# First expert of a mixture-of-experts block: its raw weights loaded two stages earlier, its first rows one barrier earlier, and its weight split shared out over three engines

## The chip, the cores and the metric

The kernel runs on one core of one Trainium2 chip. The metric is the device time of one execution, in microseconds. In the profile the engines are PE (TensorE, with its weight loads as PEld), DVE (VectorE), ACT (ScalarE), POOL (GpSimd) and SP (SyncE, which here only issues transfers).

## The reference

A tensor x of 4 x 2048 x 256 is layer-normed and goes through two branches: a linear-attention block with an MLP, whose result is s, and a causal-attention block with a mixture of experts, whose result g is passed through SiLU. The output is `x + s * silu(g)`. All is float32. The part that the change touches is the expert stage:

```python
ln2 = _layernorm(hidden_after_attn, ...).reshape(-1, H_)        # 8192 tokens x 256
top_p, top_i = jax.lax.top_k(softmax(ln2 @ router_weight.T), 2)  # 16 experts, 2 of them a token
cap = ceil(T * 2 / 16 * 1.25)                                    # 1280 rows an expert
buf = zeros((16, cap + 1, 256)).at[exp_idx, pos_c].add(ln2[tok] * keep)
h1 = gelu(einsum('ech,efh->ecf', buf, moe_w1))                   # 256 -> 512
h2 = einsum('ecf,ehf->ech', h1, moe_w2)                          # 512 -> 256
out_ent = h2[exp_idx, pos_c] * (gate * keep)
```

## The kernel before

The program is a chain of blocks. At the end of each, all five engines meet at a barrier. In order of time (from the span's start): a setup, the causal-attention front and the routing (to 389.8 us); `attend(0, scatters=True)`, the linear attention and MLP of batches 0 and 1, with the scattering of token rows to the experts' buffer as side work (389.9 to 953 us); the expert block (953.3 to about 1473 us); `attend(2, scatters=False)`, batches 2 and 3 with the joining of the branches as side work (to the end). Every block allocates its own SBUF tiles and gives them back at its end.

**The attention block, scattering.** Each engine has its own program, written as steps (`opening`, `first_loop`, `middle`, `second_loop`); what follows what on an engine is the order of the code, and engines wait for each other with semaphores. SP loads x in groups of four tiles of 128 tokens (`xa`, 512 KB a group) by `load_x`, and tiles of `ln2_d` into the two row buffers `lt` by `load_tile`. POOL first clears some tiles (`vn`, `nothing`, the pads of `lt`), then computes the inverse roots of the norms (`inverse_root`) and sends each `lt` tile to `buf_d` with two indirect transfers (`scatter`). The first norm of x runs SP, DVE (`xstats`, `xmv`), POOL (`xnorm`), ACT (`xnb`), PE (transpose, L1322), with nothing else to do for PE in the meantime. In the second loop SP also writes zeros over `picked_d`, 32 transfers of 512 KB from the tile `nothing` (`clear_picked`, L1030), and stores the branch's result `sout` to `s_d` (`store_s`, L1034), one tile of 128 rows at a time. SP's last acts in the block are waits: for the scatters, for the stores of `s_d` to have landed, and for the clears.

**The expert block.** 16 experts with 5 chunks of 256 rows each, 80 chunks in all. Products of float32 are made from a high and a low float32r part of each operand (`split_product`, L128 to L130, three matmuls for each pair). SP loads the chunk's rows (`rows_in`, L1720, three buffers). PE turns them (`turn_rows`, L1745); DVE (`rows_out`) copies two tag columns (`gate`, `home`, L1830 and L1831), scales the turned rows from PSUM (`rows_t`, L1835) and splits them (`rows_hi` L1840, `rows_lo` L1842). PE multiplies with the expert's up weights into PSUM; ACT makes two GELU copies (`hid`, `hid_hi`, L1731); DVE subtracts (`hid_lo`, L1863); PE multiplies with the down weights; DVE scales the result by the gate (`h2`, L1849); POOL sends it to `picked_d` (`send`, L1804). PE's order for chunk i is: turn the rows of i + 1, up product of i, down product of i - 1. DVE's is: `rows_out(i + 1)`, both halves of `hid_lo` of i, `result_out(i - 1)`.

The weights of expert x lie in `up_w[x % 2]` and `down_w[x % 2]` (512 KB each), loaded by POOL's queue (`load_weights`, L1787 and L1788). POOL splits them with four instructions (`split_weights`: up high, up low, down high, down low; L1797 and L1798), each of which counts up `weights_split`. At the start of the block POOL issues the loads of experts 0 and 1, splits expert 0, loads 2, splits 1, loads 3, and then sends and splits in turn. The up product of an expert waits for the second count of its four (`4 * x + 2`), the down product for the fourth.

Of the kernel before, what the change touches and what calls it, by code (L numbers as in the profile page):

```python
# [28 lines left out]
P = 128  # L29
# [104 lines left out]
def build(nc, a, out):  # L134
    nc.disable_value_cache = True
    ctx = ExitStack()
    with ctx:
# [754 lines left out]

        OPEN, LAG, FIRST_STEPS, SECOND_STEPS, LATE = 14, 18, BT + 5, BT + 6, 3
        X_BANK, QK_BANKS, V_BANKS, TURN_BANK, PHIK_BANK = 2, (6, 4), (5, 3), 7, 0

        def attend(first, scatters):
# [4 lines left out]
            with ExitStack() as mem:  # L901
# [106 lines left out]
                with nc.Block() as block:  # L1008
                    @block.sync
                    def _(sp):  # L1010
# [46 lines left out]
                        if scatters:  # L1057
# [52 lines left out]
                    def _(pool):  # L1110
# [63 lines left out]

                        flow(opening, first_loop, middle, second_loop)
# [506 lines left out]
        with ExitStack() as own:  # L1682
            CHUNK = 2 * P
            CHUNKS = CAP // CHUNK
            FC = FFN // P
            ROWS_AHEAD, H2_RING, TAG_RING = 3, 3, 6
            rows_in = [sb(f"rows_in{p}", [P, 2, ROW], F32, own) for p in range(ROWS_AHEAD)]
# [3 lines left out]
            up_w = [sb(f"up_w{p}", [P, HALVES, FFN], F32, own) for p in range(2)]  # L1691
            down_w = [sb(f"down_w{p}", [P, FC, E], F32, own) for p in range(2)]
# [7 lines left out]
            rows_loaded, weights_in = [sem(f"rows_loaded{p}") for p in range(ROWS_AHEAD)], [sem("weights_in0"), sem("weights_in1")]  # L1700
# [5 lines left out]
            rows_split, hid_split, weights_split = sem("e_rows_split"), sem("e_hid_split"), sem("weights_split")  # L1706
            N_CHUNKS = NX * CHUNKS

            def chunk_of(dram, i):

                return dram.rearrange("(t i p) e -> p t i e", p=P, i=2)[:, i]

            with nc.Block() as block:
                @block.sync
                def _(sp):
                    for i in range(N_CHUNKS):
                        p = i % ROWS_AHEAD
                        if i >= ROWS_AHEAD:
                            sp.wait_ge(tag_made, 2 * (i - ROWS_AHEAD + 1))
                        sp.dma_start(rows_in[p][:], chunk_of(buf_d, i)).then_inc(rows_loaded[p], 16)  # L1720

                @block.scalar
                def _(act):
                    for i in range(N_CHUNKS):
                        p = i % 2
                        for half in range(2):
                            act.wait_ge(e_up, 2 * i + half + 1)
                            if half == 0 and i >= 2:
                                act.wait_ge(e_down, i - 1)
                            for dst in (hid[p], hid_s[p][0]):  # L1730
                                act.activation(dst[:, 2 * half:2 * half + 2].rearrange("p f c -> p (f c)"),  # L1731
                                               bank[half][:], ACT.Gelu_apprx_tanh).then_inc(e_hid, 1)

                @block.tensor
                def _(pe):
# [13 lines left out]
                    def down(i):  # L1749
                        x, p = i // CHUNKS, i % 2  # L1750
                        if i >= 2:
                            pe.wait_ge(h2_made, i - 1)
                        pe.wait_ge(weights_split, 4 * x + 4)
                        pe.wait_ge(hid_split, 2 * i + 2)
                        for r in range(2):
                            mm = split_product(pe, bank[4 + p][:, r * E:(r + 1) * E],
                                               [[w[:, f, r * P:(r + 1) * P] for w in hid_s[p]] for f in range(FC)],
                                               [[w[:, f] for w in down_s[x % 2]] for f in range(FC)])
                        mm.then_inc(e_down, 1)

                    turn_rows(0)
                    for i in range(N_CHUNKS):
# [3 lines left out]
                        if i % CHUNKS == 0:  # L1766
                            pe.wait_ge(weights_split, 4 * x + 2)
# [14 lines left out]
                def _(pool):  # L1782
                    def load_weights(x):
                        odd = x % 2
                        if x >= 2:
                            pool.wait_ge(weights_split, 4 * (x - 1))
# [3 lines left out]
                    def split_weights(x):  # L1790
# [4 lines left out]
                        step = Chain(pool, weights_split, 4 * x)  # L1795
# [28 lines left out]
                def _(dve):  # L1824
# [27 lines left out]
                    rows_out(0)  # L1852
                    for i in range(N_CHUNKS):
# [13 lines left out]

        attend(2, scatters=False)
# [30 lines left out]
```

## Time and profile before

| | us |
|---|---|
| median of 3 runs | 2038.44 (2034.1 to 2043.3) |
| the profiled execution, whole | 2036.94 |
| its span, first to last instruction | 2035.2 |
| PE busy in the span | 1805.6 (89%) |
| DVE, POOL, ACT busy | 1370.6 (67%), 961.6 (47%), 818.9 (40%) |
| granted PE clock, mean | 0.951 of full |

The page of a profile gives each engine's busy time and where idle time was spent; the trace behind it can be asked for the instructions of one engine in one stretch, in order of time. A row of such an answer reads: start in us, duration in us, engine, line, operation, output<-inputs, shape, number of instructions merged, and in brackets the idle time of the engine just before with what ended it. Engine names with a q are an engine's queue issuing a transfer; the time of such a row is the issue, not the transfer.

### The profile page before, as it was taken

What the parts mean: (1) busy time and instruction counts of PE and PEld (TensorE: products, weight loads), DVE (VectorE), ACT (ScalarE), POOL (GpSimd) and SP (SyncE); (2) the same over time, 40 slices, a digit from 0 to 9 for tenths busy, and PEclk for the clock granted to TensorE, in tenths of its full rate; (3) what the DMA queues carried; (4) which work ended last, traced back from release to release, by engine and by line L of the source; (5) the groups of instructions that cost most, each with busy time, mean ns of one, the idle gap of its engine ahead of it and who ended that gap; (6) DMA issues with size and microseconds to landing.
All of it is one profiled execution on the core that took longest, in us unless ns stands there. A gap on an engine that the chain in (4) does not pass through costs nothing. (4 is left out here: it accounts for less than half of the span.)

```text
span 2035.2 us, 37234 instructions
## 1 busy us (share of the span) xinstructions
PE 1805.6 (89%) x12776; PEld 1615.9 (79%) x12776; DVE 1370.6 (67%) x3573; ACT 818.9 (40%) x1945; POOL 961.6 (47%) x1500
## 2 busy tenths in 40 slices
PE   2699998299999998996999999999868999998998
PEld 1477776275898867995999999999856699975998
DVE  2698885653566535553777777777558488795786
ACT  1466664164233453231333333333247233472432
POOL 4466663066456465552656566566333133340431
PEclk7799998599999999998999999999979999999999
DMA  4454432123434123233333333332136012362121
GB/s 113 176 179 173 173 137 71 44 69 109 144 122 138 61 87 138 95 131 101 95 124 119 106 116 121 100 118 72 53 110 205 25 53 79 100 186 63 53 72 56
DMA packets 163510, 218.29 MB, mean 107 GB/s; under 512 B 22874, under 2 KB 144931, under 8 KB 161294
## 3 DMA queue, kind: packets, MB, share of 16 engines
q1 hardware_dynamic: 140574, 166.61, 25.5%
q0 software_dynamic: 18464, 49.49, 6.9%
q8 instruction: 97, 1.59, 0.3%
q10 hardware_dynamic: 4304, 0.02, 0.1%
q14 instruction: 71, 0.58, 0.1%
HBM read 114.94 MB, written 107.22 MB: 109 GB/s over the span
## 5 line engine op out<-in xcount | busy, mean ns | idle before, releaser
L1804 POOL DMA_INDIRECT picked_d<-h,home x160 | 162.7, 1017 | 193.1 <-DVE h L1849 158.6
L1731 ACT ACTIVATE hid<-bank 128x512 f32<-128x512 f32 x160 | 95.6, 597 | 333.7 <-PE bank L130 333.7
L128 PE MATMUL bank<-rows_hi,up_hi 128*128 128x256 f32 x640 | 189.0, 295 | 10.0 <-POOL up_lo L1798 7.7
L130 PE MATMUL bank<-rows_hi,up_lo 128*128 128x256 f32 x640 | 182.4, 285 | 0.0
L129 PE MATMUL bank<-rows_lo,up_hi 128*128 128x256 f32 x640 | 182.3, 285 | 0.0
L130 PE MATMUL bank<-down_hi,hid_lo 128*128 128x256 f32 x640 | 181.1, 283 | 0.0
L128 PE MATMUL bank<-down_hi,hid_hi 128*128 128x256 f32 x640 | 181.1, 283 | 0.0
L129 PE MATMUL bank<-down_lo,hid_hi 128*128 128x256 f32 x640 | 181.1, 283 | 0.0
L1138 POOL DMA_INDIRECT buf_d<-lt,to_row x128 | 134.2, 1048 | 85.5 <-POOL lt L1134 41.7
L1437 PE MATMUL bank<-wconv,knt 128*128 128x128 f32 x1280 | 154.5, 276 | 0.0
L1863 DVE TENSOR_TENSOR hid_lo<-hid,hid_hi 128x512 fp32r<-128x512 f32 x160 | 113.2, 715 | 56.5 <-ACT hid_hi L1731 53.2
L1437 PEld LDWEIGHTS bank<-wconv,knt 128*128 128x128 f32 x1280 | 149.8, 193 | 0.0
L1120 POOL TENSOR_SCALAR cnorm<-cmv 128x1 f32<-128x1 f32 x64 | 15.3, 239 | 282.1 <-DVE cmv L1640 281.2
L129 PE MATMUL bank<-w_lo,gel_hi 128*128 128x256 f32 x512 | 147.4, 288 | 0.0
L130 PE MATMUL bank<-w_hi,gel_lo 128*128 128x256 f32 x512 | 147.3, 288 | 0.0
L128 PE MATMUL bank<-w_hi,gel_hi 128*128 128x256 f32 x512 | 147.2, 287 | 0.0
L128 PE MATMUL bank<-ant_hi,w_hi 128*128 128x256 f32 x512 | 145.4, 284 | 0.0
L1302 ACT ACTIVATE tk<-bank,b1c 128x256 f32<-128x256 f32 x256 | 107.3, 472 | 89.8 <-PE bank L130 86.9
L129 PE MATMUL bank<-ant_lo,w_hi 128*128 128x256 f32 x512 | 142.9, 279 | 0.0
L130 PE MATMUL bank<-ant_hi,w_lo 128*128 128x256 f32 x512 | 142.9, 279 | 0.0
L1659 DVE TENSOR_TENSOR gel_lo<-tk,gel_hi 128x256 fp32r<-128x256 f32 x256 | 128.8, 503 | 8.9
L128 PEld LDWEIGHTS bank<-rows_hi,up_hi 128*128 128x128 f32 x640 | 124.1, 194 | 10.6 <-POOL up_lo L1798 8.1
(307 smaller groups left out, 5581.3 us busy)
## 6 DMA issues: line engine op xcount, KB each, us to landing
buf_d<-zeros SPq DMA_DIRECT2D x16, 1360.0 KB, 7.1
rows_in<-buf_d SPq DMA_DIRECT2D x80, 272.0 KB, 2.8
lt<-ln_d SPq DMA_DIRECT2D x128, 128.0 KB, 2.2
picked_d<-nothing SPq DMA_DIRECT2D x32, 512.0 KB, 3.3
job_picked<-picked_d SPq DMA_DIRECT2D x64, 256.0 KB, 2.9
x<-in_x SPq DMA_DIRECT2D x16, 512.0 KB, 4.3
after_d<-after SPq DMA_DIRECT2D x16, 512.0 KB, 2.9
ln_d<-ln SPq DMA_DIRECT2D x16, 512.0 KB, 2.9
```

Of the source, the lines that this page charges most:

```text
L128: pe.matmul(dst, hi, mhi, start=start and i == 0, stop=False)
L129: pe.matmul(dst, hi, mlo, start=False, stop=False)
L130: mm = pe.matmul(dst, lo, mhi, start=False, stop=end)
L1120: step.also(pool.tensor_scalar(n[3], mv_[0], -1.0, None, ALU.mult))
L1138: pool.indirect_dma_start(buf_d, bass.IndirectOffsetOnAxis(to_row[:, job, k:k + 1], axis=0), lt[p][:, k], None, bounds_check=SLOTS - 1, oo ...
L1302: act.activation(gel[:, f % 4], bank[f // 2 % 2][:, f % 2 * PAIR * P:(f % 2 + 1) * PAIR * P], ACT.Gelu, bias=b1c[:, f:f + 1]).then_inc(gel ...
L1437: mm = pe.matmul(conv[:, j * P:(j + 1) * P], attnt[:, j, k * P + tap:k * P + tap + P], wconv[:, j, tap], start=False, stop=j == 1 and tap ...
L1659: dve.tensor_tensor(lo[:, f], gel[:, f % 4], hi[:, f], ALU.subtract).then_inc(gel_split, 1)
L1731: act.activation(dst[:, 2 * half:2 * half + 2].rearrange("p f c -> p (f c)"), bank[half][:], ACT.Gelu_apprx_tanh).then_inc(e_hid, 1)
L1804: pool.indirect_dma_start(picked_d, bass.IndirectOffsetOnAxis(home[i % TAG_RING][:, r:r + 1], axis=0), h2[p][:, r], None, bounds_check=PIC ...
L1863: dve.tensor_tensor(lo[:, part], hid[p][:, part], hi[:, part], ALU.subtract).then_inc(hid_split, 1)
```

## The change

- **Raw weights of expert 0.** `up_w0` and `down_w0` now live from the attention block on (`early`), and POOL issues their two loads at the start of `attend(0)`, after its memsets (`load_first_weights`). In the expert block POOL loads expert 1 only before it starts on expert 0's split.
- **First rows.** The three `rows_in` buffers live from the attention block on too; two of them serve as `lt` there. SP issues the loads of chunks 0 to 2 at the end of the attention block, once all scatters have landed and behind the last store of `s_d`, and before its wait for that store. The loop in the expert block starts at chunk 3.
- **Split of expert 0.** ACT makes the high part of the up weights, DVE the low part after `rows_out(0)` (semaphore `first_up`), and POOL both parts of the down weights, which now are the first two counts of `weights_split`; `SPLITS(x, k)` gives the counts of the others, two lower than before. PE's first up product waits for `first_up` 2, and so does POOL before it loads expert 2 over expert 0's raw weights.
- **Room.** `nothing` shrinks from 1024 to 256 elements a partition and is read four times over by each clear (`to_broadcast`), 1 KB pieces in place of 4 KB ones.

```diff
+        early = ExitStack()
+        up_w0, down_w0 = sb("up_w0", [P, HALVES, FFN], into=early), sb("down_w0", [P, FC, E], into=early)
+        rows_in = [sb(f"rows_in{p}", [P, 2, ROW], into=early) for p in range(ROWS_AHEAD)]
+        def load_first_weights(pool):
+
+            pool.dma_start(up_w0[:], a["w1_t"][0].rearrange("(j p) f -> p j f", p=P)).then_inc(weights_in[0], 16)
+            pool.dma_start(down_w0[:], a["w2_t"][0].rearrange("(j p) f -> p j f", p=P)).then_inc(weights_in[0], 16)
...
-                    lt = [mine(f"lt{p}", [P, 2, ROW]) for p in range(2)]
-                    nothing = mine("nothing", [P, 4, E])
+                    lt = rows_in[0:2]
+                    nothing = mine("nothing", [P, E])
...
-                            sp.dma_start(picked_d.rearrange("(n p i) e -> p n i e", p=P, i=4)[:, n], nothing[:]).then_inc(picked_clear, 16)
+                            sp.dma_start(picked_d.rearrange("(n p i) e -> p n i e", p=P, i=4)[:, n], nothing[:].unsqueeze(1).to_broadcast((P, 4, E))).then_inc(picked_clear, 16)
...
                             for q in scattered:
                                 sp.wait_ge(q, 32 * EACH)
+                            for i in range(ROWS_AHEAD):
+                                sp.dma_start(rows_in[i][:], chunk_of(buf_d, i)).then_inc(rows_loaded[i], 16)
                             for q in s_out:
                                 sp.wait_ge(q, 16 * BT)
...
+                        if scatters:
+                            load_first_weights(pool)
                         flow(opening, first_loop, middle, second_loop)
...
+            def SPLITS(x, k):
+
+                return 4 * x + k - 2
...
                 @block.scalar
                 def _(act):
+                    act.wait_ge(weights_in[0], 32)
+                    act.activation(up_s[0][0][:], up_w[0][:], ACT.Copy).then_inc(first_up, 1)
...
                         if i % CHUNKS == 0:
-                            pe.wait_ge(weights_split, 4 * x + 2)
+                            if x == 0:
+                                pe.wait_ge(first_up, 2)
+                            else:
+                                pe.wait_ge(weights_split, SPLITS(x, 2))
...
-                    load_weights(0)
                     load_weights(1)
-                    for x in range(2):
-                        split_weights(x)
-                        load_weights(x + 2)
+                    pool.wait_ge(weights_in[0], 32)
+                    step = Chain(pool, weights_split)
+                    step(pool.tensor_copy(down_s[0][0][:], down_w[0][:]))
+                    step(pool.tensor_tensor(down_s[0][1][:], down_w[0][:], down_s[0][0][:], ALU.subtract))
+                    pool.wait_ge(first_up, 2)
+                    load_weights(2)
+                    split_weights(1)
+                    load_weights(3)
...
                     rows_out(0)
+                    dve.wait_ge(first_up, 1)
+                    dve.tensor_tensor(up_s[0][1][:], up_w[0][:], up_s[0][0][:], ALU.subtract).then_inc(first_up, 1)
                     for i in range(N_CHUNKS):
```

How the instructions stand on two engines. GpSimd at the start of the expert block, before:

```order
L1787 DMA up_w<-in_w_t 128x2x512
L1788 DMA down_w<-in_w_t 128x4x256
L1787 DMA up_w<-in_w_t 128x2x512
L1788 DMA down_w<-in_w_t 128x4x256
L1797 CAST up_hi<-up_w 128x1024 [waits weights_in0]
L1798 TENSOR_TENSOR up_lo<-up_w,up_hi 128x1024 [waits weights_split]
L1797 CAST down_hi<-down_w 128x1024 [waits weights_split]
L1798 TENSOR_TENSOR down_lo<-down_w,down_hi 128x1024 [waits weights_split]
```

The same place with the change:

```order
L1810 DMA up_w<-in_w_t 128x2x512
L1811 DMA down_w<-in_w_t 128x4x256
L1834 CAST down_hi<-down_w 128x1024 [waits weights_in0]
L1835 TENSOR_TENSOR down_lo<-down_w,down_hi 128x1024 [waits weights_split]
L1810 DMA up_w<-in_w_t 128x2x512 [waits weights_split,first_up]
L1811 DMA down_w<-in_w_t 128x4x256
L1820 CAST up_hi<-up_w 128x1024 [waits weights_in1]
```

Two loads and the two up instructions have left the head of the block; the down split comes first, and the load of expert 2 behind it waits for DVE's up split. VectorE at the start of the same block, before:

```order
L1840 CAST rows_hi<-rows_t 128x512 [waits rows_made]
L1842 TENSOR_TENSOR rows_lo<-rows_t,rows_hi 128x512 [waits e_rows_split]
L1830 COPY gate<-rows_in 128x2 [waits rows_turned]
L1831 CAST home<-rows_in 128x2
L1835 TENSOR_SCALAR rows_t<-bank,ln2w,ln2b 128x256 [waits e_rows_split]
```

And with the change:

```order
L1867 CAST rows_hi<-rows_t 128x512 [waits rows_made]
L1869 TENSOR_TENSOR rows_lo<-rows_t,rows_hi 128x512 [waits e_rows_split]
L1881 TENSOR_TENSOR up_lo<-up_w,up_hi 128x1024 [waits first_up]
L1857 COPY gate<-rows_in 128x2 [waits rows_turned]
L1858 CAST home<-rows_in 128x2
L1862 TENSOR_SCALAR rows_t<-bank,ln2w,ln2b 128x256 [waits e_rows_split]
```

`up_lo` stands between the rows of chunk 0 and those of chunk 1. GpSimd at the start of the attention block, with the change (before, the two loads are not there and `nothing` is 128x1024):

```order
L1134 MEMSET nothing 128x256
L1136 MEMSET rows_in 128x2x14 x2
L909 DMA up_w<-in_w_t 128x2x512
L910 DMA down_w<-in_w_t 128x4x256
L1141 TENSOR_SCALAR xnorm_0<-xmv_0 128x4 [waits ax_mv]
```

The two loads stand between the memsets and the first norm of x.

## Rows read from the trace of the kernel before

**Rows 1.** Waits in 951 to 1475 us: who, for whom, total us, times, longest.

```profile
PE bank L128 <- POOL up_lo L1798: 7.7, 1, 7.7
```

**Rows 2.** Busy time in a stretch: PE, PEld, DVE, ACT, POOL, clock, DMA share, GB/s.

```profile
951.00:1470.00 519.00, 500.32 (x4160) 499.08 (x4160) 381.13 (x721) 175.13 (x321) 303.93 (x256) 0.98 0.34 107
```

**Rows 3.** PE, in order of time: first turn, first up product, up product of chunk 2.

```profile
956.26 1.12 PE L1745 MATMUL bank<-ident,rows_in 128*128 128x128 f32 x4 [5.68 <-DMA rows_in<-buf_d]
...
966.48 0.58 PE L128 MATMUL bank<-rows_hi,up_hi 128*128 128x256 f32 x1 [7.68 <-POOL up_lo L1798]
...
980.17 0.39 PE L128 MATMUL bank<-rows_hi,up_hi 128*128 128x256 f32 x1 [2.27 <-DVE rows_lo L1842]
```

**Rows 4.** POOL, in order of time, at the start of the expert block.

```profile
953.84 0.83 POOL L1787 DMA_DIRECT2D up_w<-in_w_t  x1 [26.55 <-POOLq L1008]
...
967.61 2.37 POOL L1798 TENSOR_TENSOR down_lo<-down_w,down_hi 128x1024 fp32r<-128x1024 f32 x1
970.54 0.73 POOL L1787 DMA_DIRECT2D up_w<-in_w_t  x1 [0.56 <-POOL down_lo L1798]
...
972.03 1.05 POOL L1797 CAST up_hi<-up_w 128x1024 fp32r<-128x1024 f32 x1
973.17 2.74 POOL L1798 TENSOR_TENSOR up_lo<-up_w,up_hi 128x1024 fp32r<-128x1024 f32 x1
...
977.09 2.47 POOL L1798 TENSOR_TENSOR down_lo<-down_w,down_hi 128x1024 fp32r<-128x1024 f32 x1
```

**Rows 5.** DVE, in order of time, the same stretch.

```profile
957.42 0.17 DVE L1830 COPY gate<-rows_in 128x2 f32<-128x2 f32 x1 [6.37 <-PE bank L1745]
...
959.05 0.69 DVE L1842 TENSOR_TENSOR rows_lo<-rows_t,rows_hi 128x512 fp32r<-128x512 f32 x1
...
970.56 0.69 DVE L1863 TENSOR_TENSOR hid_lo<-hid,hid_hi 128x512 fp32r<-128x512 f32 x1 [8.59 <-ACT hid_hi L1731]
...
973.56 2.37 DVE L1830 COPY gate<-rows_in 128x2 f32<-128x2 f32 x1
...
975.91 0.98 DVE L1835 TENSOR_SCALAR rows_t<-bank,ln2w,ln2b 128x256 f32<-128x256 f32 x2
...
977.39 2.72 DVE L1842 TENSOR_TENSOR rows_lo<-rows_t,rows_hi 128x512 fp32r<-128x512 f32 x1
```

**Rows 6.** SP's queue on either side of the barrier, in order of time.

```profile
951.08 0.32 SPq L1034 DMA_DIRECT2D s_d<-sout  x1
...
953.34 1.41 SPq L1720 DMA_DIRECT2D rows_in<-buf_d  x3
```

**Rows 7.** ACT's group on the page: shape and count, busy us, mean ns of one, idle before.

```profile
L1731 ACT ACTIVATE hid<-bank 128x512 f32<-128x512 f32 x160 | 95.6, 597 | 333.7 <-PE bank L130 333.7
```

**Rows 8.** Busy time by stretch around chunk 2 (columns as in rows 2).

```profile
980.10:984.00 3.90, 3.83 (x19) 3.83 (x20) 3.83 (x10) 1.08 (x2) 2.56 (x3) 0.56 0.62 199
```

**Rows 9.** PE in attend(2): a first matmul behind a shorter gap, and the next.

```profile
1729.17 0.38 PE L1469 MATMUL bank<-brow,one_rows 128*128 128x256 f32 x1 [1.61 <-DVE gel_lo L1659]
...
1729.51 0.28 PE L129 MATMUL bank<-w_lo,gel_hi 128*128 128x256 f32 x1
```

**Rows 10.** Start of attend(0): POOL's memset, DVE's first instruction.

```profile
389.97 0.95 POOL L1113 MEMSET nothing<- 128x1024 f32 x1
...
394.43 0.75 DVE L1506 BATCH_NORM_STATS2 xstats<-xa 128x6 f32<-128x256 f32 x2 [5.04 <-DMA xa<-in_x]
```

**Rows 11.** DMA queues in 956 to 957 us: packets, MB, share of 16 engines.

```profile
q0 software_dynamic: 41, 0.17, 50.1%
q1 hardware_dynamic: 114, 0.11, 34.6%
```

**Rows 12.** The clears' own line (L1030), its 32 transfers from issue to landing.

```profile
DMA to landing us min/median/max: 2.8/3.3/9.4
```

**Rows 13.** SP's queue, a clear and what it issues next.

```profile
567.86 0.43 SPq L1030 DMA_DIRECT2D picked_d<-nothing  x1
574.38 0.81 SPq L1025 DMA_DIRECT2D lt<-ln_d  x2
```

More of the change, by code:

```diff
@@ L891, in build, with chunk_of @@
         MEANS, MAXS, NORMS, KVS = 10, 7, 4, 14
+        CHUNK = 2 * P
+        CHUNKS = CAP // CHUNK
+        FC = FFN // P
+        ROWS_AHEAD, H2_RING, TAG_RING = 3, 3, 6
+        early = ExitStack()
+        up_w0, down_w0 = sb("up_w0", [P, HALVES, FFN], into=early), sb("down_w0", [P, FC, E], into=early)
+        rows_in = [sb(f"rows_in{p}", [P, 2, ROW], into=early) for p in range(ROWS_AHEAD)]
+        rows_loaded, weights_in = [sem(f"rows_loaded{p}") for p in range(ROWS_AHEAD)], [sem("weights_in0"), sem("weights_in1")]
+        weights_split, first_up = sem("weights_split"), sem("first_up")
+        def chunk_of(dram, i):
+            return dram.rearrange("(t i p) e -> p t i e", p=P, i=2)[:, i]
+        def load_first_weights(pool):
+            pool.dma_start(up_w0[:], a["w1_t"][0].rearrange("(j p) f -> p j f", p=P)).then_inc(weights_in[0], 16)
+            pool.dma_start(down_w0[:], a["w2_t"][0].rearrange("(j p) f -> p j f", p=P)).then_inc(weights_in[0], 16)
         OPEN, LAG, FIRST_STEPS, SECOND_STEPS, LATE = 14, 18, BT + 5, BT + 6, 3
@@ L1682, in build @@
         with ExitStack() as own:
[L1683 to L1687, printed above, removed]
             gate = [sb(f"gate{p}", [P, 2], F32, own) for p in range(TAG_RING)]
@@ L1690, in build @@
             rows_t = sb("rows_t", [P, HALVES, CHUNK], F32, own)
-            up_w = [sb(f"up_w{p}", [P, HALVES, FFN], F32, own) for p in range(2)]
-            down_w = [sb(f"down_w{p}", [P, FC, E], F32, own) for p in range(2)]
+            up_w = [up_w0, sb("up_w1", [P, HALVES, FFN], F32, own)]
+            down_w = [down_w0, sb("down_w1", [P, FC, E], F32, own)]
             hid = [sb(f"hid{p}", [P, FC, CHUNK], F32, own) for p in range(2)]
@@ L1699, in build @@
             h2 = [sb(f"h2_{p}", [P, 2, E], F32, own) for p in range(H2_RING)]
-            rows_loaded, weights_in = [sem(f"rows_loaded{p}") for p in range(ROWS_AHEAD)], [sem("weights_in0"), sem("weights_in1")]
             h2_out = [sem(f"h2_out{p}") for p in range(H2_RING)]
@@ L1715, in _ @@
                 def _(sp):
-                    for i in range(N_CHUNKS):
+                    for i in range(ROWS_AHEAD, N_CHUNKS):
                         p = i % ROWS_AHEAD
@@ L1752, in down @@
                             pe.wait_ge(h2_made, i - 1)
-                        pe.wait_ge(weights_split, 4 * x + 4)
+                        pe.wait_ge(weights_split, SPLITS(x, 4))
                         pe.wait_ge(hid_split, 2 * i + 2)
@@ L1785, in load_weights @@
                         if x >= 2:
-                            pool.wait_ge(weights_split, 4 * (x - 1))
+                            pool.wait_ge(weights_split, SPLITS(x - 2, 4))
                         pool.dma_start(up_w[odd][:], a["w1_t"][x].rearrange("(j p) f -> p j f", p=P)).then_inc(weights_in[odd], 16)
@@ L1794, in split_weights @@
                         pool.wait_ge(weights_in[odd], x // 2 * 32 + 32)
-                        step = Chain(pool, weights_split, 4 * x)
+                        step = Chain(pool, weights_split, SPLITS(x, 0))
                         for w, (hi, lo) in ((up_w[odd], up_s[odd]), (down_w[odd], down_s[odd])):
@@ L1866, in _ @@
                     result_out(N_CHUNKS - 1)
+        early.close()
         attend(2, scatters=False)
```

4 lines of the change are left out of this document (1 added, 3 removed).

## The prediction

> **What bounds the kernel now.** I first read the totals: PE is busy for 89% of the span, so in most of the kernel only what PE does or waits for counts. Then the expert block as one stretch: 4160 matmuls keep PE busy for 500.32 of 519 us [rows 2], that is 0.120 us a matmul at a clock of 0.98. So this block can give back only what lies outside those 500 us. The waits of the stretch say where: PE waited 7.7 us once for the low part of expert 0's up weights [rows 1], 5.68 us for its first rows ahead of that, and 2.27 us for the rows of chunk 2 behind it [rows 3]. After these, no wait of PE over the rest of the 80 chunks is long enough for the list. All three lie in the first 30 us of the block, and the change touches the first two directly.
>
> In order of time: the last store of the attention block is issued at 951.08, the new block starts at 953.34 [rows 6], PE turns the first rows at 956.26 and starts its first up product at 966.48 [rows 3]. Call that last time S; everything in the next 500 us hangs on it.
>
> **The head of the block.** Three chains must end before S now.
>
> - The rows. SP issues chunk 0's load right behind the store, so at 951.08 + 0.32 = 951.4 and not at 953.34. It took 956.26 - 953.34 = 2.92 us from issue to PE; the same from 951.4 is 954.3. PE's turn of 1.12 us [rows 3] ends at 955.45. The three issues take 1.41 us [rows 6], to 952.8, ahead of SP's wait for the last store. The block began 2.26 us after that store's issue [rows 6], and SP's wait for its landing is what stands last in the old block, so I take the start to follow the landing, at about 953, and cost the issues at nothing; uncovered they would cost up to 1.4 us, but of the block's start alone.
> - The high part of the up weights on ACT: one instruction of 128x1024, twice the shape of a GELU of 597 ns [rows 7], so 1.2 us from 953.4. ACT's function table is loaded after it and is covered by the wait for the first up product. Done by 954.6, not on the path.
> - POOL: two load issues of 0.83 us from 953.84, a cast of 1.05 us, a subtraction of 2.37 us [rows 4], with 0.1 between them: cast 955.5 to 956.55, subtraction 956.6 to 959.0. The weights have landed hundreds of us before.
>
> DVE meets POOL here. In the trace of before the two exclude each other whenever both work from SBUF: a copy of two columns, normally 0.17 us, took 2.37 and ended at 975.93 when POOL's subtraction of 973.17 + 2.74 ended at 975.91; `rows_lo`, normally 0.69 us, took 2.72, begun beside the POOL subtraction that ended at 979.56 [rows 4, 5]. The scaling out of PSUM beside POOL's next cast kept its 0.98 for two [rows 5]. So in the new head the two tag copies and the scaling get done beside POOL's cast (955.45 to at most 957.6), and the first cast from SBUF, `rows_hi`, waits for 959.0; should it slip in first, POOL's subtraction is 0.5 later and the end is the same. Then `rows_hi` 0.50 (976.89 to 977.39 in [rows 5]), `rows_lo` 0.69, and the new `up_lo`. No row has that one on DVE: its half-size twin takes 0.69, so it costs between 0.69 and 1.38; I take 1.3, near the upper end, since the time grows with the length but for the start. 959.0 + 0.5 + 0.7 + 1.3 = **S = 961.5, a gain of 5.0 us**. Without the exclusion S would be 955.45 + 2.3 (rows_out from 957.42 to 959.74 [rows 5]) + 1.3 = 959.05, a gain of 7.4. If the rows came no earlier than now, DVE would still wait for 959.0, and then do copies and scaling too: S = 962.7, a gain of 3.8. These are the ends for this term.
>
> The Trainium skill (SBUF — State Buffer, section Who interferes with whom) says that VectorE in a two-port mode, or with two SBUF inputs against a GpSimd operation that reads SBUF, shuts GpSimd out for a whole instruction and the other way round. By that rule `up_lo` on VectorE cannot run beside GpSimd's down split; the trace agrees, by the 2.72 us of `rows_lo` [rows 5].
>
> **Chunks 1 and 2.** POOL, released by `first_up` at S, starts expert 1's split 0.56 + 1.5 us later (issue of two loads [rows 4]), at S + 2.1; before it was S + 5.55 [rows 3, 4]. DVE meanwhile does `rows_out(1)`, which before was already done: S to S + 2.3. First `hid_lo` was due at 970.56, S + 4.1 [rows 5], and finds POOL's subtraction, S + 3.4 to S + 5.8. Going on by turns: `hid_lo` to S + 6.5, POOL's cast to S + 7.5, second `hid_lo` to S + 8.2 (PE wants it at S + 7.9: 0.3 late), POOL's subtraction to S + 10.6, and `rows_out(2)` 2.3 us to S + 12.9. Before, up product 2 began at 980.17, S + 13.7, after a wait of 2.27 [rows 3]. So **0.7 us more gained**, and PE's wait there shrinks to about 1.3. Bounds: 2.27 gained if POOL and DVE miss each other, 1 lost if they meet once more.
>
> After the wait of 2.27 us PE ran at a granted clock of 0.56 for 3.9 us, the lower of its two levels (1.2 and 2.4 GHz) for most of it: 19 matmuls in 3.83 us [rows 8], which at 0.120 take 2.3. After a gap of 1.61 us elsewhere it stayed at the full clock, 0.12 us from start to start [rows 9]. I take it that a wait of 1.3 us keeps the clock: **1.5 us gained**, with 0 as the other end. The slow first 4 us after S stay as they are, since PE idles before S in either case.
>
> **The start of the attention block.** Nothing but the x tile is wanted there: DVE waited 5.04 us for it, until 394.43 [rows 10], and PE waits for the chain behind DVE. POOL now issues 1 MB of weights from about 390.4 (its memset of 0.95 [rows 10] shrinks to a quarter). In the microsecond that began 2.2 us after its first issue of 953.84 [rows 4], that queue had 50.1% of the DMA engines against 34.6% for SP's [rows 11]. So from 392.6 on the x tile shares. The two queues together moved 0.28 MB in 84.7% of the engines' time, 0.33 MB/us; if half of the tile's 512 KB is still to go, halving the rate costs 0.26 / 0.33 = 0.8 us. **0.8 us lost**; nothing if the tile is in by then, and at most 1.6 if it gets a third of the rate. The second x tile and the `lt` tiles come later by up to 3 us and are wanted later than that.
>
> The Trainium skill (DMA: Bandwidth & Descriptors, section Queues, rings and completion order) has each DMA engine take turns between queues, a packet at a time. That rule speaks against this part of the change, as it puts the weights beside the x tile and not behind it. The trace agrees as far as both queues hold a share in one microsecond [rows 11]; if they went one after the other, the term would be 0.
>
> **The clears.** Four times as many pieces of a quarter the size. A clear lands in 3.3 us [rows 12] and the next transfer is issued 574.38 - 567.86 = 6.5 us after it [rows 13], so up to 3.2 us more of landing costs nothing. I take 0.
>
> **The sum.** -5.0 - 0.7 - 1.5 + 0.8 = -6.4 us. Against the profiled execution: 2036.94 - 6.4 = 2030.5 us (its span 2035.2 to 2028.8; 1.7 us lie outside). The median of the runs lies 1.5 above the profiled one, so I forecast 2038.44 - 6.4 = **2032.0 us**, 0.3% less.
>
> **The rivals.**
> 1. *The second wait stays.* POOL and DVE meet once more around chunk 2, PE waits 2 us again and its clock falls: -5.0 + 0 + 0 + 0.8 = -4.2, 2034.2. For it: the turns of the two engines were worked out to tenths, and each such meeting costs one to two us [rows 4, 5].
> 2. *No exclusion in the head.* DVE's operations get ahead of POOL's: -7.4 - 2.27 - 1.5 + 0.8 = -10.4, 2028.0. Against it: two rows that show the exclusion.
> 3. *Weights beside x cost more, rows gain less:* -3.8 + 1.6 = -2.2, 2036.2. It needs two bad ends at once.
> 4. *Slower, through the clears.* If a clear of 1 KB pieces takes over 6.5 us to land, the `lt` tile behind it comes late, POOL waits with the scatter, and the norm behind it on POOL holds up PE. It decides from a landing of 6.5 us in place of 3.3; beyond it, each of the 32 clears costs its excess. At an excess of 0.6 us, 19 us: 2038.4 - 6.4 + 19 = 2051. Against it: other 1 KB pieces move at the full rate, since SP's share above was 0.11 MB in 114 packets for 34.6% of the engines, 0.32 MB/us for all [rows 11].
> 5. *The change does not do what it says* would be that the old waits on POOL still hold PE; the order of the instructions excludes that.
>
> **How the numbers follow.** Forecast 0.50; rival 1 0.23; rival 2 0.12; rival 3 0.09; rival 4 0.06. From 0.5% on (10.2 us; about what a measurement of this kernel can tell from no change) it is faster in rival 2 for the most part and in the forecast where the runs spread in its favour (they spread over 9.2 us): 0.16. Slower by as much: 0.06, rival 4 and a little of the spread. Within: 0.78. The range takes in rivals 1 to 3 with a little of the spread at either end: 2026 to 2038.
>
> **What would show it.** In the profile of the changed kernel: POOL's `down_lo` ends near 959, and DVE's `rows_hi` or `rows_lo` beside it is stretched to 2 us or more; `up_lo` on DVE takes 1.2 to 1.4 us; PE's wait for it ends about 10.5 us after the last store's issue and not 15.4; PE waits 1 to 1.5 us at chunk 2, and the clock there is near 1. DVE's wait for x at the start of the attention block is 5.5 to 6.5 us. The forecast is wrong if the block starts later against the last store than 2.3 us, if `up_lo` waits for ACT, or if the landing of the clears goes beyond 6.5 us.

## The result, and the profile after

| | before | changed |
|---|---|---|
| median of 18 runs, us | 2039.42 (2034.10 to 2046.57) | 2031.10 (2025.81 to 2039.37) |
| profiled execution, us | 2036.94 | 2031.21 |
| its span, us | 2035.2 | 2029.5 |

The ratio is 0.9957, 95% interval 0.9944 to 0.9970: 6 to 11 us faster, where 6.4 were forecast; the medians differ by 8.3. Single runs of one kernel spread over 12 to 14 us, so the steps are read from the traces, by marks that stand close together. **T0** is the end of the last `sout` on DVE, **S** the start of the first up product. The third mark is PE's turn of chunk 4's rows; from there on the turns come 6.2 us apart in every kernel here, so what a kernel has gained or lost by then stays.

PE at the head of the expert block, changed kernel, in order of time (answers to [rows 3]):

```profile
953.74 1.97 PE L1765 MATMUL bank<-ident,rows_in 128*128 128x128 f32 x8 [3.77 <-DMA rows_in<-buf_d]
960.43 0.58 PE L128 MATMUL bank<-rows_hi,up_hi 128*128 128x256 f32 x1 [4.72 <-DVE up_lo L1881]
...
968.43 0.36 PE L128 MATMUL bank<-down_hi,hid_hi 128*128 128x256 f32 x1 [0.26 <-DVE hid_lo L1892]
...
972.83 0.39 PE L128 MATMUL bank<-rows_hi,up_hi 128*128 128x256 f32 x1 [0.86 <-DVE rows_lo L1869]
```

The wait for the weights fell from 7.68 to 4.72 us and has another releaser, DVE's `up_lo`. The wait at chunk 2 fell from 2.27 to 0.86 us, and a new one of 0.26 us stands at the first down product. SP and ACT on either side of the barrier, each from its own engine's timeline (answers to [rows 6]):

```profile
950.90 1.44 SPq L1102 DMA_DIRECT2D rows_in<-buf_d  x3
...
952.88 1.06 ACT L1743 ACTIVATE up_hi<-up_w 128x1024 fp32r<-128x1024 f32 x1 [10.27 <-PEq L1027]
953.95 1.28 ACT L1751 ACT_TABLE_LOAD   x1
```

The new block starts 2.45 us after T0 = 950.43 (ACT's first instruction); before it was 2.30 (953.34 [rows 6] less 951.04, the end of the last `sout` there). The three row issues ahead of SP's wait therefore cost 0.15 us at most. ACT's high part takes 1.06 us, for 1.2 forecast, and the table load lies behind it, as forecast. POOL and DVE in the same stretch (answers to [rows 4, 5]):

```profile
954.96 1.06 POOL L1834 CAST down_hi<-down_w 128x1024 fp32r<-128x1024 f32 x1
956.11 2.58 POOL L1835 TENSOR_TENSOR down_lo<-down_w,down_hi 128x1024 fp32r<-128x1024 f32 x1
960.93 0.74 POOL L1810 DMA_DIRECT2D up_w<-in_w_t  x1 [2.24 <-DVE up_lo L1881]
...
967.82 2.71 POOL L1821 TENSOR_TENSOR down_lo<-down_w,down_hi 128x1024 fp32r<-128x1024 f32 x1
```

```profile
950.01 0.42 DVE L1695 TENSOR_TENSOR sout<-bank,xnb 128x256 f32<-128x256 f32 x1 [2.54 <-PE bank L130]
954.90 0.17 DVE L1857 COPY gate<-rows_in 128x2 f32<-128x2 f32 x1 [4.46 <-PE bank L1765]
...
956.07 0.43 DVE L1867 CAST rows_hi<-rows_t 128x512 fp32r<-128x512 f32 x1
956.53 2.71 DVE L1869 TENSOR_TENSOR rows_lo<-rows_t,rows_hi 128x512 fp32r<-128x512 f32 x1
959.16 1.21 DVE L1881 TENSOR_TENSOR up_lo<-up_w,up_hi 128x1024 fp32r<-128x1024 f32 x1
...
964.51 3.77 DVE L1892 TENSOR_TENSOR hid_lo<-hid,hid_hi 128x512 fp32r<-128x512 f32 x2 [0.47 <-ACT hid_hi L1751]
968.21 2.36 DVE L1857 COPY gate<-rows_in 128x2 f32<-128x2 f32 x1
```

`rows_lo` is the stretched one, 2.71 us for 0.69 of work; it ends 0.55 us behind POOL's subtraction (959.24 against 958.69). Later the two `hid_lo` and a tag copy lie across expert 1's split. In a second profile of the changed kernel the order at both meetings was the other one: there the tag copy waited for POOL's cast, `rows_hi` for POOL's subtraction (to 960.27), `rows_lo` took 0.69 us behind it, and S came at T0 + 10.20:

```profile
956.83 1.05 DVE L1857 COPY gate<-rows_in 128x2 f32<-128x2 f32 x1 [4.57 <-PE bank L1765]
...
958.88 1.67 DVE L1867 CAST rows_hi<-rows_t 128x512 fp32r<-128x512 f32 x1
```

The marks of both kernels, with each kernel's second profile, taken with the experiments:

| us | before | before, again | changed | changed, again |
|---|---|---|---|---|
| T0 to S | 15.44 | 14.83 | 10.00 | 10.20 |
| wait at chunk 2 | 2.27 | 1.97 | 0.86 | 0.19 |
| S to turn of chunk 4 | 21.03 | 21.02 | 18.25 | 18.23 |
| T0 to turn of chunk 4 | 36.5 | 35.9 | 28.3 | 28.4 |
| T0 to first x load of attend(2) | 525.8 | 525.2 | 517.6 | 517.7 |

So the expert stage gives 7.4 to 8.2 us. In the first pair of profiles the spans differ by 5.7 only: the attention stage from its first x load to T0 was 0.8 shorter in the changed kernel, and attend(2), where the change alters nothing, 3.1 longer. The attention stage took 560.3 to 564.5 us over the twelve profiles of kernels that have it as before or as changed, and T0 to attend(2) came out within 0.6 us where a kernel was profiled twice; most of the spread of the runs thus lies in stages other than the expert block.

### The profile page after: what moved, and what is told of

Read it like the earlier page. It is cut to its first block and busy times, and to the rows that moved or that the text cites. A ratio compares the mean times of both kernels' runs of the same rounds, so it can differ in the third digit from the quotient of the medians.

```text
span 2029.5 us, 37234 instructions
## 1 busy us (share of the span) xinstructions
PE 1806.6 (89%) x12776; PEld 1616.2 (80%) x12776; DVE 1374.5 (68%) x3574; ACT 819.2 (40%) x1946; POOL 956.1 (47%) x1498
## 5 line engine op out<-in xcount | busy, mean ns | idle before, releaser
L1159 POOL DMA_INDIRECT buf_d<-rows_in,to_row x128 | 133.6, 1044 | 84.5 <-POOL rows_in L1155 39.2
```

Of the source, the lines that this page charges most:

```text
L1159: pool.indirect_dma_start(buf_d, bass.IndirectOffsetOnAxis(to_row[:, job, k:k + 1], axis=0), lt[p][:, k], None, bounds_check=SLOTS - 1, oo ...
```

## The experiments

### Only the early weights

```diff
-                            for i in range(ROWS_AHEAD):
-                                sp.dma_start(rows_in[i][:], ...)
...
-                    step(pool.tensor_copy(down_s[0][0][:], down_w[0][:]))
-                    step(pool.tensor_tensor(down_s[0][1][:], ...))
-                    pool.wait_ge(first_up, 2)
+                    split_weights(0)
```

> Only the raw weights of expert 0 are loaded early; the rows are loaded in the expert block as before, and POOL alone splits (up high, up low, down high, down low). All times from T0, the end of the last attention tile's sum on DVE, to S, the first up product: 15.4 us before, 10.0 in the changed kernel. My theory (a DVE and a POOL instruction that both work from SBUF exclude each other): POOL's up split is done at T0 + 8.0, DVE's tag copies wait for it, and its rows_hi or rows_lo for POOL's down split: S at T0 + 12.7. Rival (no exclusion, each chain by itself): rows ready at T0 + 8.6, weights at 8.0, S at T0 + 8.7.

S came at T0 + 12.24 (964.69, T0 = 952.45), 0.46 sooner than the exclusion gives and 3.5 later than the chains alone. DVE, then POOL, each in order of time:

```profile
958.92 1.45 DVE L1846 COPY gate<-rows_in 128x2 f32<-128x2 f32 x1 [6.47 <-PE bank L1761]
...
961.84 2.71 DVE L1858 TENSOR_TENSOR rows_lo<-rows_t,rows_hi 128x512 fp32r<-128x512 f32 x1
```

```profile
958.00 2.34 POOL L1814 TENSOR_TENSOR up_lo<-up_w,up_hi 128x1024 fp32r<-128x1024 f32 x1
...
961.52 2.47 POOL L1814 TENSOR_TENSOR down_lo<-down_w,down_hi 128x1024 fp32r<-128x1024 f32 x1
```

The tag copy ends when POOL's up subtraction does (960.34), and `rows_lo` half a microsecond behind the down one. PE waits for `rows_lo`, no longer for the weights. T0 to the turn of chunk 4 is 30.0 us: the early weights alone bring about 6 of the 8 us (5.8 or 6.5, by the profile of before that is taken).

### The rows loaded late

```diff
-                            for i in range(ROWS_AHEAD):
-                                sp.dma_start(rows_in[i][:], ...)
...
-                    for i in range(ROWS_AHEAD, N_CHUNKS):
+                    for i in range(N_CHUNKS):
```

> The changed kernel with the first three row loads back in the expert block. Theory of exclusion: rows are turned at T0 + 6.3, but DVE can copy from SBUF only after POOL's down_lo at T0 + 8.1, so rows_out ends at 10.4 and up_lo at 11.6: S at T0 + 11.7, 1.7 us later than in the changed kernel (10.0). Rival (chains alone): the rows come 2.0 us later and S with them, T0 + 9.9 without exclusion, T0 + 12.0 if only the difference of the row loads is added to what was measured.

S at T0 + 11.27, within 0.5 of the exclusion's 11.7, but only 0.7 from the 12.0 that the rival allowed, so the mark alone does not decide. The rows do: DVE's tag copy lay across POOL's subtraction again, and everything behind it ran at its plain length:

```profile
958.12 1.67 DVE L1855 COPY gate<-rows_in 128x2 f32<-128x2 f32 x1 [6.26 <-PE bank L1763]
...
961.25 0.69 DVE L1867 TENSOR_TENSOR rows_lo<-rows_t,rows_hi 128x512 fp32r<-128x512 f32 x1
961.86 1.22 DVE L1879 TENSOR_TENSOR up_lo<-up_w,up_hi 128x1024 fp32r<-128x1024 f32 x1
```

PE's first turn starts at T0 + 5.1 here and at T0 + 3.3 in the changed kernel: the early rows come 1.8 us sooner and bring 1.2 (29.5 against 28.3 to the turn of chunk 4). The rest went into DVE's waiting for POOL, which with the early rows is longer (2.71 us for `rows_lo`, against 1.67 for the tag copy here). Against the early weights alone (30.0) the share-out without early rows brings 0.5.

### All four splits on POOL, with early weights and rows

```diff
-                    act.activation(up_s[0][0][:], up_w[0][:], ACT.Copy).then_inc(first_up, 1)
...
+                    split_weights(0)
...
-                    dve.tensor_tensor(up_s[0][1][:], up_w[0][:], up_s[0][0][:], ALU.subtract).then_inc(first_up, 1)
```

> The changed kernel with early weights and early rows, but with all four split instructions of expert 0 on POOL as before (up first). It asks what the share-out over ACT, DVE and POOL brings. Theory of exclusion: POOL's up_lo ends where down_lo ended, at T0 + 8.3, and rows_lo follows it: S at T0 + 8.9, 1.1 us sooner than in the changed kernel, since DVE has no up_lo to do. Rival (the share-out is what makes the head short): S later than T0 + 10.0, by up to the 3.5 us of a whole up split on POOL.

S at T0 + 9.88: neither. The share-out over three engines makes S no sooner (10.0 to 10.2 with it), so the rival falls; but the 8.9 is missed by 1.0 as well. DVE and PE:

```profile
956.63 0.93 DVE L1848 COPY gate<-rows_in 128x2 f32<-128x2 f32 x1 [4.68 <-PE bank L1763]
...
958.57 1.67 DVE L1858 CAST rows_hi<-rows_t 128x512 fp32r<-128x512 f32 x1
960.27 1.41 DVE L1860 TENSOR_TENSOR rows_lo<-rows_t,rows_hi 128x512 fp32r<-128x512 f32 x1
```

```profile
971.95 0.36 PE L128 MATMUL bank<-down_hi,hid_hi 128*128 128x256 f32 x1 [1.20 <-DVE hid_lo L1881]
...
976.34 0.39 PE L128 MATMUL bank<-rows_hi,up_hi 128*128 128x256 f32 x1 [0.84 <-DVE rows_lo L1860]
```

`rows_hi` did not get in ahead of POOL's subtraction, and between `rows_hi` and `rows_lo` POOL got its next cast in, which I had not counted. The tag copy waited too, for POOL's first cast (0.93 us for 0.17 of work); in the changed kernel it started 0.06 us ahead of that cast in one profile and ran free (0.17), and 0.05 us behind it in the other and took 1.05. What the share-out is worth comes later: with POOL's splits of experts 0 and 1 back to back, PE waits 1.20 us at the first down product. The turn of chunk 4 comes at T0 + 30.3, 2.0 later than with the share-out, and no sooner than with the early weights alone (30.0). The early rows and the share-out pay together: 1.7 us, against 0 and 0.5 singly. The single ones rest on one profile each, and two profiles of the kernel before differ by 0.6 at this mark, so 0 and 0.5 are not told apart; the 1.7 is above that.

### POOL's down split behind the up split

```diff
                     pool.wait_ge(weights_in[0], 32)
+                    pool.wait_ge(first_up, 2)
                     step = Chain(pool, weights_split)
```

> The changed kernel, but POOL waits for the up split (first_up 2) before it starts its down split. Theory of exclusion: nothing works on POOL while DVE does rows_out(0) and up_lo, so rows_lo takes 0.7 us and not 2.7, and S is at T0 + 8.0 in place of 10.0; POOL's down split is done by T0 + 12, well before the down product at S + 7.9; chunk 2's rows come without a wait; the stage from the last store's issue to attend(2)'s first x load falls from 517.5 to about 514.6 us. Rival: the down split put back costs at the down product or at chunk 2 what the head gains, stage 517.5 or more.

S at T0 + 8.05, and 8.00 in a second profile: the forecast to 0.05 us. With nothing on POOL, `rows_lo` took 0.69 us. But the stage is 518.6 us and not 514.6, and the rival is right on the whole. DVE and PE at chunk 2:

```profile
965.95 2.36 DVE L1857 COPY gate<-rows_in 128x2 f32<-128x2 f32 x1
...
969.78 2.72 DVE L1869 TENSOR_TENSOR rows_lo<-rows_t,rows_hi 128x512 fp32r<-128x512 f32 x1
```

```profile
972.56 0.38 PE L128 MATMUL bank<-rows_hi,up_hi 128*128 128x256 f32 x1 [2.00 <-DVE rows_lo L1869]
```

DVE met two of POOL's subtractions within chunk 2's rows, PE waited 2.00 us for them and went on at the lower clock (0.65 in the 4 us behind). 2.0 us gained at S, 3.0 lost behind it.

### Expert 1's split moved too

```diff
+                    pool.wait_ge(first_up, 2)
                     step = Chain(pool, weights_split)
...
                     load_weights(2)
-                    split_weights(1)
-                    load_weights(3)
                     for i in range(N_CHUNKS):
                         send(i)
+                        if i == 0:
+                            split_weights(1)
+                            load_weights(3)
```

> The changed kernel with two moves on POOL: the down split of expert 0 waits for the up split, and the split of expert 1 with the load of expert 3 comes behind the first send instead of ahead of it. The stage is counted from the last store's issue, about T0, to attend(2)'s first x load: 525.7 us before, 517.6 in the changed kernel, 518.6 with the first move alone, which brought S to T0 + 8.05 but made PE wait 2.0 us at chunk 2 and left it at the low clock behind that. Theory (DVE and POOL are one resource here, so what counts is when POOL's splits lie beside DVE's first three chunks): no wait of PE at the down product or at chunk 2 beyond 0.3 us, clock full from S + 4 on, stage 515.0. Rival (POOL's split of expert 1 costs DVE the same wherever it stands): a wait of 1 to 2 us appears at chunk 3 or 4, stage 517 or more. Whole time by the theory: 0.994 to 0.995 of before, 2.5 us under the changed kernel.

S at T0 + 8.11, and PE's turns come 6.2 us apart from chunk 2's rows on, with no wait between them; the turn of chunk 4 comes at T0 + 25.6, the stage takes 514.9 us (515.0 expected). DVE still met POOL, at chunk 4 among others, but there PE did not need the rows yet:

```profile
969.51 0.69 DVE L1870 TENSOR_TENSOR rows_lo<-rows_t,rows_hi 128x512 fp32r<-128x512 f32 x1
...
981.61 2.78 DVE L1870 TENSOR_TENSOR rows_lo<-rows_t,rows_hi 128x512 fp32r<-128x512 f32 x1
```

Whole time: 0.9951 of before (0.9931 to 0.9970, 12 runs, median 2030.95). The changed kernel on the same chip had 0.9964 (0.9947 to 0.9980, median 2031.17). The stage is 2.8 us shorter in the trace; the whole times do not tell the two apart.

> The changed kernel itself, once more beside the kernel before on this chip: 0.9957 of it, stage 517.6 us, S at T0 + 10.0, a wait of 0.9 us at chunk 2.

The repeat holds, but for the wait at chunk 2, 0.19 us in place of 0.9: the clock rose 6.0 us behind S and not 2.9, the first up products took longer, and the same rows were then almost in time. The turn of chunk 4 did not move by this (18.23 and 18.25), since DVE sets it.

### Expert 1's split moved alone

> The changed kernel with the second move alone: POOL's split of expert 1 and load of expert 3 behind the first send; the down split of expert 0 stays ahead of first_up. Theory: S stays at T0 + 10.0, the waits of 0.26 us at the first down product and of 0.86 us at chunk 2 go, stage 516.4. Rival (the waits come from DVE's own length, as rows_out(1) is late): they stay, stage 517.6.

This is the second part of the edit above, alone. S at T0 + 9.96 and both waits gone, as the theory has it; but the stage took 517.2 us, not 516.4, nearer to the rival's 517.6. In this profile the clock again rose late, 6.1 us behind S, and the turn of chunk 4 came at S + 17.9; with both moves it had risen after 4.8 and the turn came at S + 17.5, with no wait either. The move removes DVE's limit, and what is left goes by when the clock rises: over all thirteen profiles that was 2.9 to 6.1 us behind S.

### The weights ahead of x in the same queue

```diff
                         if scatters:
+                            load_first_weights(sp)
                         load_x(first, 0)
...
-                            load_first_weights(pool)
```

> The changed kernel with expert 0's two raw weight loads issued by SP ahead of the first x tile instead of by POOL beside it, so that the x tile lies behind 1 MB in the same queue (a semaphore count is moved from one semaphore to another for it). The prediction costed the loads beside x at 0.8 us and 0 was seen. Theory (the x tile is exposed, and cost nothing since POOL's queue sent its first packets only 3.4 us after the issue, when the tile was in): DVE's first statistics come 3 to 4 us later after the block's start than the 4.5 us of now, and the attention stage from first x load to T0 goes from 560.4 to 563.5 or more. Rival (the start of the stage has slack, or loads in one queue do not delay each other): under 1 us in both.

DVE's first statistics, this kernel and then the changed one:

```profile
395.76 0.75 DVE L1529 BATCH_NORM_STATS2 xstats<-xa 128x6 f32<-128x256 f32 x2 [9.26 <-DMA xa<-in_x]
```

```profile
394.50 0.75 DVE L1529 BATCH_NORM_STATS2 xstats<-xa 128x6 f32<-128x256 f32 x2 [4.95 <-DMA xa<-in_x]
```

The wait grew by 4.3 us, of which 1.0 is SP's own time for the two issues, so the x tile is exposed to what lies ahead of it in its queue. The end of the stage does not show it: from the first x load to T0 it took 559.0 us (560.0 from SP's first issue), a little under the 560.3 to 564.5 of the others and not the 563.5 expected. PE's sixteenth turn of an x tile shows where it went. In this kernel it came at 463.92, 76.9 us after SP's first issue of the block (387.00); in the changed one at 464.58, 74.5 us after 390.05. So 2.4 of the 4.3 us are left there; the other twelve profiles lie at 74.3 to 74.7, so this is clear. At the first matmul of the second loop it came at 129.8, and the others spread over 125.9 to 128.6: something is left, but how much cannot be said, and by T0 nothing can be seen of it. In the changed kernel no cost of the loads on POOL's queue is to be seen (74.5 at that turn, 74.7 before); DMA queues in 393 to 394 us and then in 394 to 395 us (packets, MB, share of 16 engines):

```profile
q1 hardware_dynamic: 373, 0.37, 105.8%
```

```profile
q1 hardware_dynamic: 218, 0.21, 59.0%
q0 software_dynamic: 47, 0.19, 52.5%
```

The weights were issued at 390.65 and their first packets moved at 394.3, 3.6 us later, as the x tile came in. It is so in all ten profiles with these loads beside x: no packet of theirs for 3.6 us, with SP's queue holding about 90% of the engines or more over the last 1.2 us of it, and the first ones in the 0.2 us in which SP's share began to fall. In the kernel before, in the expert block, POOL's queue began 2.2 us behind its issue (2.4 in the second profile), and there too SP's queue had held the engines until then; the shares in 955.5 to 956, 956.0 to 956.2 and 956.6 to 956.8 us:

```profile
q1 hardware_dynamic: 171, 0.18, 100.4%
```

```profile
q1 hardware_dynamic: 63, 0.06, 94.9%
q0 software_dynamic: 1, 0.00, 11.0%
```

```profile
q0 software_dynamic: 10, 0.04, 50.3%
q1 hardware_dynamic: 3, 0.00, 4.8%
```

A fixed starting time of POOL's queue does not give both 2.2 and 3.6 us. That its loads found no room until SP's had moved fits both, but no run sets it apart from a start that varies for another reason.

### A longer wait at chunk 2

```diff
+                        if i == 2:
+                            for t in spare:
+                                dve.tensor_tensor(t[:], ..., ALU.add)
                         dve.tensor_copy(hi[:], rows_t[:]).then_inc(rows_split, 1)
```

> The changed kernel with two spare DVE additions (128x1024 and 128x512, 1.8 us together) ahead of rows_hi of chunk 2, so that PE waits there about 2.6 us in place of 0.86 and everything else is as it was. It asks what the length of that wait does to the clock behind it: in the changed kernel the turn of chunk 4's rows comes 18.2 us after S. Theory (behind a wait of 2 us or more PE runs at its lower level for some microseconds, behind 0.9 it does not): the turn comes at S + 18.2 + 1.8 + 1.5 = 21.5, granted clock 0.5 to 0.7 in the first 4 us behind the wait. Rival (the lower clock seen in the kernel before had another cause): S + 20.0, clock 1.00.

The rival is right. PE waited 2.53 us and came back at the full clock; the turn of chunk 4 came at S + 19.9, the length of the wait later and no more. PE, and the stretch behind the wait (columns as in [rows 2]):

```profile
972.32 0.38 PE L128 MATMUL bank<-rows_hi,up_hi 128*128 128x256 f32 x1 [2.53 <-DVE rows_lo L1874]
972.55 0.28 PE L129 MATMUL bank<-rows_lo,up_hi 128*128 128x256 f32 x1
```

```profile
972.30:976.30 4.00, 3.98 (x33) 3.98 (x34) 3.93 (x10) 1.89 (x4) 1.11 (x2) 1.00 0.52 178
```

### Two repeats, for the clock

> The kernel before, profiled once more, to see whether the low clock behind its wait at chunk 2 belongs to the program. Theory (it does, as the wait of 2.27 us recurs): wait 2.2 to 2.4 us, then a clock of 0.5 to 0.7 for about 4 us, turn of chunk 4's rows at S + 21.0. Rival (it depends on when the wait falls, as the 2.53 us wait of long_gap kept the clock): the wait is there, the clock stays at 1.00, turn at S + 19.5.

> The kernel down_after once more, for the same question on a wait of 2.00 us. Theory (the wait itself brings the low clock): turn of chunk 4's rows at S + 21.2 again. Rival: clock 1.00 behind the wait, turn at S + 19.6.

The low clock recurs in both. The stretches behind a wait of 1.97 us (the kernel before) and of 1.96 us (`down_after`):

```profile
976.70:980.70 4.00, 3.94 (x22) 3.94 (x23) 3.93 (x11) 1.09 (x2) 2.56 (x3) 0.63 0.61 207
```

```profile
974.40:978.40 4.00, 3.96 (x23) 3.96 (x24) 3.93 (x10) 1.08 (x2) 2.58 (x4) 0.67 0.65 202
```

22 or 23 matmuls in 4 us, where `long_gap` has 33. Four waits of 1.96 to 2.27 us were followed by the low clock, one of 2.53 was not, and none of the short ones (0.19 to 1.20) was. A short wait is safe in every profile here; the length alone does not decide a long one. One more thing differs in these five profiles: behind S the clock had risen after 2.9 us in `long_gap`, and after 3.8, 4.4, 4.9 and 5.0 us in the four that lost it. No run varies that by itself.

## Why the prediction was right, step by step

**The head, -5.0 forecast, -5.4 measured** (15.44 to 10.00; with the second profiles -4.6). The mechanism is the exclusion of DVE and POOL, and four kernels bear it out, `weights_only`, `rows_late`, `down_after` and the changed one: T0 + 12.2, 11.3, 8.05 and 10.0 against 12.7, 11.7, 8.0 and, from the prediction, 10.5. `down_after` shows it most plainly: with nothing on POOL the same `rows_lo` took 0.69 us in place of 2.71. The exclusion missed `pool_splits` by 1.0, as `rows_hi` too had to wait there and POOL then took one turn more between it and `rows_lo`. The sum was 0.46 too long in three small places: `rows_hi` did get in first, and POOL's subtraction ended at T0 + 8.26, 0.3 later than worked out and not the 0.5 allowed for; `rows_lo` ended 0.55 behind it, not 0.7; `up_lo` takes 1.21 us, not 1.3. In the second profile `rows_hi` waited, and S was 10.20: as the prediction had it, the order between the two hardly matters. That the tag copies would run beside POOL's cast held in one profile only, and there by 0.06 us; where they waited, the scaling behind them was still done before POOL's subtraction ended, so it cost next to nothing. The Trainium skill (SBUF — State Buffer, section Who interferes with whom) says that the instruction that starts first holds the shared pair to its end; the traces agree: every stretched row above ends with POOL's instruction or up to 0.6 us behind it, the work left.

**Chunks 1 and 2, -0.7 forecast.** The turns of POOL and DVE came as worked out: 0.3 us late at the first down product forecast, 0.26 measured; the wait at chunk 2 1.3 forecast, 0.86 measured, up product 2 at S + 12.4 and not 12.9, which makes it -1.3. That is the first term that was mis-sized, by 0.6 us: from the first `hid_lo` on each exchange of turns went 0.1 to 0.2 us faster than worked out, and POOL's last subtraction ended at S + 10.1, not 10.6.

**The clock, -1.5 forecast.** The amount is right: from up product 2 to the turn of chunk 4 it took 7.34 us before (S + 13.69 to S + 21.03) and 5.85 in the changed kernel (12.40 to 18.25), and in neither of its profiles does the clock fall behind the wait. The reason was too simple. The prediction read one gap of 2.27 us with and one of 1.61 without a fall as a matter of length; `long_gap` has 2.53 without. That the slow stretch behind S would stay as it was did not hold either: it lasted 2.9 and 6.0 us in the two profiles of the changed kernel, and 3.8 and 4.4 before; it did not reach the sum, since DVE and not PE set the start of up product 2 (S + 12.40 and 12.38). With a wait under 1 us the question does not arise, so the result did not depend on it.

**The start of the attention block, +0.8 forecast, 0 measured.** This step failed. The x wait was 4.95 us and not 5.5 to 6.5 (5.04 before). The prediction had the weights share the engines with the x tile from 2.2 us behind their issue on; they moved no packet for 3.6 us, and the x tile was all but in by then. It read one microsecond in which both queues held a share [rows 11] as sharing, but in steps of 0.2 us that microsecond is mostly a handing over: SP's queue falls from 95% to 5% while POOL's rises from 11% to 50%. The prediction had named this case, one queue after the other, and given it a cost of 0. The cause of the late start stays open. `weights_before_x` shows besides that of a late x tile a part is lost on the way, 4.3 us having become 2.4 after 16 tiles.

**The clears, 0 forecast.** They now land in 3.5 us in place of 3.3 [rows 12], far from the 6.5 at which rival 4 begins; single ones took up to 8.8, and up to 9.4 before:

```profile
DMA to landing us min/median/max: 3.2/3.5/8.8
```

**The sum.** Expert stage -7.2 forecast, -7.4 to -8.2 measured; start of the attention block +0.8 forecast, 0 measured. The misses point the same way, so the fall was larger than the 6.4 forecast: 8.3 between the medians, with 6 to 11 as the interval. That 2031.1 us was measured for 2032.0 is in part luck, since the median before came out 1.0 higher over 18 runs than the 2038.44 of 3 runs that the forecast started from. Rival 1 (a second wait of 2 us with a low clock) did not come true for this kernel, but did for `down_after`, one line away from it.

**What stays open.** What decides the clock behind a wait of about 2 us. The Trainium skill (TensorE: Matmul & The Clock Gate, section Part 1: The HAM clock gate) says that the chip's watch over PE's activity runs freely and is not tied to the kernel; by that rule the same wait could come out either way from one execution to the next. Both kernels that were profiled twice lost the clock both times, and the third, profiled once, did not; that is too little to tell the rule from a cause within the kernels. What decides when the clock rises behind S stays open as well.

## What to carry to other kernels

When DVE and GpSimd both work out of SBUF, plan them as one resource: place GpSimd's long instructions where DVE's next result is not yet waited for. Moving a split off the head gained 2 us there and lost 3 us two chunks later, until the next split was moved as well. Take the parts of such a change singly, too: loading one expert's weights early made 6 of the 8 us, and the other two parts, half a microsecond at most each alone, 1.7 together. And read a share of the DMA engines in stretches short enough to tell sharing from one queue following another.

## What the runs showed of the hardware that was not expected

- Turns between DVE and GpSimd: when both wait, the one that waited takes the next turn, even between two DVE instructions that follow at once (`rows_hi` 1.67 and `rows_lo` 1.41 us in one chunk, for 0.43 and 0.69 of work).
- A wait of PE of 2.53 us kept the full clock, while waits of 1.96, 1.97, 2.00 and 2.27 us were followed by a granted clock of 0.56 to 0.67 for 4 us.
- A load on GpSimd's queue moved its first packets 3.6 us after its issue in ten profiles and 2.2 to 2.4 us in two, each time as SP's queue, which had held about all the DMA engines, let go of them.
- The clock rose 2.9 to 6.1 us behind the first up product, in the same kernel too (2.9 and 6.0).
- 4.3 us of delay at the first tile of a stage had shrunk to 2.4 after 16 tiles, and at the stage's end nothing was left that could be seen.
